# State space in groups of four tiles, mixture with the loop over experts outside

## The edit

State space: four groups of four tiles. Per group TensorE transposes four tiles, multiplies them by one stationary weight of 128 columns (B and C together, 512 moving columns), gets the steps (dt) per tile, the scores of the four tiles, and the spans of the group. C, which then lies on partitions 64 to 127, is copied down by VectorE. Softplus, decays and the tiles' own terms are computed per group, between the projections of other groups; GpSimd's work for the first tiles waits for their group alone.

Mixture: 64 steps, the experts outside (2 to 7, then 0 and 1), pairs of tiles inside, all unrolled. Two experts' split weights are in SBUF at a time; the next expert is split while one is used. Row normalising, transposing, routing and the low-rank products lie between the first steps. Products of the first expert are held in SBUF until the router's weights are there. GpSimd adds the low-rank parts to experts 0 and 1.

```diff
+            def project(g):
+                pe.wait_ge(xT_ready, KC * (g + 1))
...
+                for c in range(KC):
+                    nc.tensor.matmul(ps[:, bc_bank(g), :], w_bc[:, c], xT[:, g % 2, c], start=(c == 0), stop=(c == KC - 1))
+                for u in range(S_GROUP):
                     for c in range(KC):
...
+                        t = g * S_GROUP + u
+                        done = nc.tensor.matmul(ps[:, DT_BANK, t * S_HEADS:(t + 1) * S_HEADS], xT[:, g % 2, c, u * P:(u + 1) * P], w_dt[:, c],
+                                                start=(c == 0), stop=(c == KC - 1))
+                done.then_inc(projected, 1)
...
+            turn_x(0)
+            pe.wait_ge(weights_loaded, WEIGHT_LOADS)
+            project(0)
+            turn_x(1)
+            project(1)
+            score(0)
             pe.wait_ge(loaded, LOADS)
...
+            span(0)
+            turn_x(2)
+            project(2)
+            score(1)
+            span(1)
+            turn_x(3)
+            project(3)
+            score(2)
+            span(2)
+            score(3)
+            span(3)
```

```diff
 # mixture, ScalarE, at the end of each step
+                if 3 <= p < 3 + MATRICES and e + 1 < M_EXPERTS:
+                    weight_high(e + 1, p - 3)
 # mixture, VectorE
+            normalise(0)
+            normalise(1)
+            x_high(0)
+            first_low(GATE)
+            normalise(2)
+            first_low(UP)
+            normalise(3)
+            x_high(1)
+            first_low(DOWN)
+            for s in range(STEPS):
+                if s >= PAIRS + LAG + 1:
+                    add(s - LAG - 1)
+                for f in range(FT):
+                    j = FT * s + f
+                    middle(j)
+                    if j >= 1:
+                        middle_low(j - 1)
+                if s < 3:
+                    x_high(2 * s + 2)
+                    x_high(2 * s + 3)
+                if s < 2:
+                    normalise(2 * s + 4)
+                    normalise(2 * s + 5)
+                if 4 <= s < 10:
+                    route(s - 4)
 # mixture, TensorE
+            turn_x(0)
+            turn_x(1)
+            for s in range(STEPS):
+                widen(s)
+                if s == 0:
+                    route_x(0)
+                    route_x(1)
+                if 1 <= s < 4:
+                    route_x(2 * s)
+                    route_x(2 * s + 1)
+                if s < 3:
+                    turn_x(2 * s + 2)
+                    turn_x(2 * s + 3)
+                if 4 <= s < 7:
+                    fold(2 * (s - 4))
+                    fold(2 * (s - 4) + 1)
+                if s >= LAG:
+                    narrow(s - LAG)
+            for s in range(STEPS - LAG, STEPS):
+                narrow(s)
```

More of the change, by code:

```diff
@@ L1205 @@
 LEVELS = SEQ.bit_length() - 1
+S_GROUP = 4
+S_GROUPS = TILES // S_GROUP
 def state_space(core, staged):
@@ L1303, in turn @@
                 if valid(t + 1):
+                    if isinstance(t, int) and t + 1 in (0, 3):
+                        pool.wait_ge(own_done, S_GROUPS if t + 1 else 1)
                     if started(t, 1):
@@ L1314, in _ @@
             ln.on_scalar(act)
[L1316 to L1330, removed]
@@ new lines, in decays @@
+            def decays(g):
+                act.wait_ge(spans_psum, g + 1)
+                for k in range(2):
+                    levels = slice(k * LEVELS // 2, (k + 1) * LEVELS // 2)
+                    nc.scalar.activation(decay[:, of_group(g), levels].rearrange("p t m h -> p m t h"),
+                                         ps[:, SPANS_BANK + k, 0:LEVELS // 2 * P].rearrange("p (m t h) -> p m t h", m=LEVELS // 2, t=S_GROUP),
+                                         ACT.Exp).then_inc(decay_ready, 1)
@@ L1339, in _ @@
-            for m in range(LEVELS):
-                act.wait_ge(spans_psum, m + 1)
-                nc.scalar.activation(decay[:, :, m, :], ps[:, m, :].rearrange("p (t h) -> p t h", h=S_HEADS), ACT.Exp).then_inc(decay_ready, 1)
+            softplus_tail(1)
+            keep_scores(0)
+            decays(0)
+            keep_xT(2)
+            biased_bc(2)
+            softplus_tail(2)
+            keep_scores(1)
+            decays(1)
+            keep_xT(3)
+            biased_bc(3)
+            softplus_tail(3)
@@ L1343, in turn @@
+            keep_scores(2)
+            decays(2)
+            keep_scores(3)
+            decays(3)
             def turn(t, place, valid):
@@ L1376, in _ @@
[L1376 to L1388, removed]
+            def normalise(g):
+                for t in range(g * S_GROUP, (g + 1) * S_GROUP):
+                    ln.normalise(xn_kept[:, t, :], t).then_inc(xn_kept_ready, 1)
@@ new lines, in shift_c, with soft_steps @@
+            def shift_c(g):
+                dve.wait_ge(bc_ready, g + 1)
+                if g >= 2:
+                    dve.wait_ge(scored, g - 1)
+                nc.vector.tensor_copy(cT[:, g % 2], bc[S_STATE:2 * S_STATE, g % 2]).then_inc(cT_ready, 1)
+            def soft_steps(g):
+                dve.wait_ge(tail_log, g + 1)
+                nc.vector.scalar_tensor_tensor(dt[:, of_group(g)], dt[:, of_group(g)], 0.0, dt_tail[:, of_group(g)], ALU.max, ALU.add).then_inc(soft_step, 1)
+                dve.wait_ge(soft_step, g + 1)
+                dve.wait_ge(rate_ready, 1)
+                nc.vector.scalar_tensor_tensor(dA[:, of_group(g)], dt[:, of_group(g)], -1.0, every(rate), ALU.mult, ALU.mult).then_inc(dA_ready, 1)
@@ new lines, in _ @@
+            normalise(0)
+            normalise(1)
+            dve.wait_ge(weights_loaded, WEIGHT_LOADS)
+            raw_steps(0)
+            shift_c(0)
+            normalise(2)
+            soft_steps(0)
+            raw_steps(1)
+            shift_c(1)
+            dve.wait_ge(loaded, LOADS)
+            own_terms(0)
+            soft_steps(1)
+            decayed_steps(0)
+            normalise(3)
+            raw_steps(2)
+            shift_c(2)
+            own_terms(1)
+            soft_steps(2)
@@ L1390, in turn @@
+            decayed_steps(1)
+            raw_steps(3)
+            shift_c(3)
+            own_terms(2)
+            soft_steps(3)
+            scores_by_level(0, 0)
+            decayed_steps(2)
+            scores_by_level(1, 1)
+            own_terms(3)
+            decayed_steps(3)
             def turn(t, place, valid):
@@ L1415, in _ @@
         def _(pe):
-            def project(t, place, valid):
-                if valid(t + 1):
-                    pe.wait_ge(xn_ready, t + 2)
-                    for c in range(KC):
[L1420 to L1438, removed]
-                        pe.wait_ge(scores_ready, t - 2)
-                    nc.tensor.matmul(ps[:, 6 + place(-1), 0:P], bcT[:, place(-1), 0], bcT[:, place(-1), 1], start=True, stop=True).then_inc(scored, 1)
@@ L1442, in _, with turn_x @@
-            pipeline(pe, project, 1)
-            pe.wait_ge(loaded, LOADS)
-            pe.wait_ge(dA_ready, 1)
-            for m in range(LEVELS):
-                nc.tensor.matmul(ps[:, m, :], spans[:, m], dA[:].rearrange("p t h -> p (t h)"), start=True, stop=True).then_inc(spans_psum, 1)
+            def turn_x(g):
+                pe.wait_ge(xn_kept_ready, S_GROUP * (g + 1))
+                if g >= 1:
+                    pe.wait_ge(xT_ready, KC * g)
+                for c in range(KC):
+                    for u in range(S_GROUP):
+                        done = nc.tensor.transpose(ps[:, XT_BANK + c, u * P:(u + 1) * P], xn_kept[:, g * S_GROUP + u, c * P:(c + 1) * P], ident[:])
+                done.then_inc(xT_psum, 1)
@@ new lines, in score, with span @@
+            def score(g):
+                pe.wait_ge(cT_ready, g + 1)
+                if g >= 1:
+                    pe.wait_ge(scores_ready, g)
+                for u in range(S_GROUP):
+                    tokens = slice(u * P, (u + 1) * P)
+                    done = nc.tensor.matmul(ps[:, SCORES_BANK, tokens], bc[0:S_STATE, g % 2, tokens], cT[:, g % 2, tokens], start=True, stop=True)
+                done.then_inc(scored, 1)
+            def span(g):
+                pe.wait_ge(dA_ready, g + 1)
+                if g >= 1:
+                    pe.wait_ge(decay_ready, 2 * g)
+                for m in range(LEVELS):
+                    k, at = SPANS_BANK + m // (LEVELS // 2), m % (LEVELS // 2)
+                    done = nc.tensor.matmul(ps[:, k, at * P:(at + 1) * P], spans[:, m], dA[:, of_group(g)].rearrange("p t h -> p (t h)"), start=True, stop=True)
+                done.then_inc(spans_psum, 1)
@@ L1451, in turn @@
                     pe.wait_ge(inputs_ready, t + 2)
+                    if isinstance(t, int) and t == -1:
+                        pe.wait_ge(bc_ready, S_GROUPS)
+                    if isinstance(t, int) and t == 0:
+                        pe.wait_ge(scores_ready, S_GROUPS)
+                        pe.wait_ge(dt_raw, S_GROUPS)
                     if started(t, 1):
@@ L1468, in turn @@
```

(220 more changed lines are left out.)

462 lines of the change are left out of this document (241 added, 221 removed).

## The program it belongs to

```python
# state space
B = (x @ B_w.T + B_b).reshape(b, t, N_GROUPS, n)
C = (x @ C_w.T + C_b).reshape(b, t, N_GROUPS, n)
dt = jax.nn.softplus(x @ dt_w.T + dt_b)
dA = jnp.transpose(dtc * A, (0, 3, 1, 2))
A_cumsum = jnp.cumsum(dA, axis=-1)
L = jnp.exp(segsum(dA))
Y_diag = jnp.einsum('bclhn,bcshn,bhcls,bcshp->bclhp', Cc, Bc, L, xdt)
...
Y = (Y_diag + Y_off).reshape(b, t, h, p) + D[None, None, :, None] * xh
return Y.reshape(b, t, d) @ out_w.T + out_b
```

## Where the time went without the edit

| | |
|---|---|
| time, median of 3 runs (lowest, highest) | 1551.05 us (1549.76 to 1553.0) |
| the profiled execution: its time, its span | 1549.3 us, 1547.5 us |
| busy share of the span: TensorE, VectorE, ScalarE, GpSimd | 87%, 66%, 48%, 25% |
| mean granted clock of TensorE | 0.913 |
| state space, from its start to its loop over tiles | about 611 to 705 us |
| state space, loop over tiles | about 705 to 780 us |
| mixture | about 1222 us to the end |
| wait of TensorE from 1272 us on, in the waits by engine | none |

### Profiler output for the unedited kernel

The page is one execution under the profiler, slowest core; times in us unless marked ns, Lnnn a source line. Parts: engine busy times, 40 slices in busy tenths (PEclk is TensorE's granted clock), DMA queues, the critical chain, the costliest instruction groups (busy, mean ns, idle before and its releaser), DMA issues. The chain is left out here.

```text
span 1547.5 us, 29633 instructions
## 1 busy us (share of the span) xinstructions
PE 1350.7 (87%) x10200; PEld 1102.6 (71%) x10200; DVE 1021.3 (66%) x1854; ACT 749.2 (48%) x1553; POOL 394.6 (25%) x488
## 2 busy tenths in 40 slices
PE   4888885499999956979956999999998689999998
PEld 3666663155556543758944888888887679999998
DVE  4777774477777646247866877778777477555555
ACT  1555554177778744230025666676666244333332
POOL 1211210434444100218615222122221145000000
PEclk9999998599999985559987999999999759999999
DMA  3000000444445101100030000000000311000000
GB/s 102 1 0 0 0 1 9 113 123 120 124 117 129 45 7 44 48 0 0 0 127 7 11 10 10 10 14 10 10 10 8 100 44 49 7 7 7 7 7 14
DMA packets 53302, 56.14 MB, mean 36 GB/s; under 512 B 7587, under 2 KB 49155, under 8 KB 50563
## 3 DMA queue, kind: packets, MB, share of 16 engines
q1 hardware_dynamic: 53254, 55.51, 12.8%
HBM read 44.61 MB, written 10.49 MB: 36 GB/s over the span
## 5 line engine op out<-in xcount | busy, mean ns | idle before, releaser
L677 DVE TENSOR_REDUCE fa_neg_max<-psum 128x2 f32<-128x512 f32 x256 | 167.7, 689 | 57.2 <-PE psum L854 56.0
L738 ACT ACTIVATE fa_probs<-psum 128x1024 f32<-128x1024 f32 x128 | 130.3, 1019 | 38.7 <-PE psum L865 35.0
L1491 PE MATMUL psum<-mo_xT_high,mo_w_high 128*128 (+1 forms) x512 | 146.4, 286 | 2.8 <-POOL mo_w_low L2064 2.8
L1491 PE MATMUL psum<-mo_xT_high,mo_w_low 128*128 (+1 forms) x512 | 145.9, 285 | 0.0
L1491 PE MATMUL psum<-mo_xT_low,mo_w_high 128*128 (+1 forms) x512 | 145.8, 285 | 0.0
L854 PE MATMUL psum<-fa_k_stack,fa_q_stack 72*128 72x256 bf16 x512 | 103.9, 288 | 35.6 <-DMA fa_k_stack<-k_parts 34.0
L2105 ACT ACTIVATE mo_silu<-psum 128x256 f32<-128x256 f32 x128 | 49.0, 384 | 171.6 <-PE psum L1491 171.6
L2224 DVE TENSOR_TENSOR mo_mid<-mo_silu,psum 128x256 f32<-128x256 f32 x128 | 53.7, 421 | 87.3 <-ACT mo_silu L2105 87.2
L1608 POOL TENSOR_TENSOR ga_q_scaled<-ga_q,ga_q_inv 128x1024 f32<-128x1024 f32 x32 | 62.1, 1941 | 163.9 <-ACT ga_q_inv L1647 163.9
L1491 PEld LDWEIGHTS psum<-mo_xT_high,mo_w_high 128*128 128x128 f32 x512 | 98.3, 192 | 3.8 <-POOL mo_w_low L2064 2.7
L1491 PEld LDWEIGHTS psum<-mo_xT_high,mo_w_low 128*128 128x128 f32 x512 | 98.4, 192 | 0.0
(11 more groups left out here) (401 smaller groups left out, 3780.8 us busy)
## 6 DMA issues: line engine op xcount, KB each, us to landing
fa_q_stack<-q_parts SPq DMA_DIRECT2D x16, 576.0 KB
fa_k_stack<-k_parts SPq DMA_DIRECT2D x16, 576.0 KB
k_parts<-fa_parts SPq DMA_DIRECT2D x80, 64.0 KB, 2.6
q_parts<-fa_parts SPq DMA_DIRECT2D x48, 64.0 KB, 5.0
x<-in_x SPq DMA_DIRECT2D x4, 512.0 KB, 5.6
fa_context<-in_ctx SPq DMA_DIRECT2D x16, 128.0 KB, 2.2
staged<-in_ga_w_q SPq DMA_DIRECT2D x1, 2048.0 KB, 9.9
ga_ctxT_k<-in_ctxT SPq DMA_DIRECT2D x16, 128.0 KB, 2.2
```

Source lines behind the costliest of these rows:

```text
L677: nc.vector.tensor_reduce(neg_max[:, b, :, h], ps[:, h % 2, :].rearrange("p (q k) -> p q k", q=2), AX.X, ALU.max, negate=True).then_inc(ma ...
L738: nc.scalar.activation(probs[:, g].rearrange("p h k q -> p h (k q)"), ps[:, 2 + 2 * (g % 2):4 + 2 * (g % 2), :], ACT.Exp).then_inc(exp_don ...
L1491: done = nc.tensor.matmul(out, lhsT[i], rhs[j], start=start and k == 0, stop=stop and k == 2)
```

## Expected

TensorE was taken as the bound, at half clock ahead of the state space's loop and full in the mixture's expert loop. 1551 minus 24 (state space) minus 13 (mixture) gave 1514 us, range 1492 to 1534.

## Measured

Run time went down by 4.1%.

The changed kernel took 1488.17 us (median of 4 runs, 1483.99 to 1495.14) against 1552.03 us for the kernel before in the same comparison. The ratio is 0.9591, with a 95% interval of 0.955 to 0.9633: 64 us less. The forecast was 1514 us, with a range of 1492 to 1534.

The account below looks back on a forecast made before the run.

Parts of the forecast that it names:

- TensorE sets the pace in the old projections, at half clock: State space ahead of its loop over tiles: TensorE busy 45 of 45 us, at granted clock 0.50.
- The work and overlap at half clock, 20 us less: State space ahead of its loop: new order at half clock starts the loop near 685 us instead of 705.
- 57 us of products and 12 us around them: State space ahead of its loop: 14 us per four tiles, 57 in all; 6 ScalarE round trips, 6 start and end.
- If the dense 512-column matmuls lift the clock: State space ahead of its loop: up to 40 us less instead of 20; chance one in three, 24 us in sum.
- The mixture's waiting ahead of the first expert, 36 us less: Mixture start: expert loop began about 48 us in; new order needs about 12 us ahead, so 36 go.
- The preamble's work in the stream, 24 us: Mixture's full TensorE stream: takes in routing 10 us, lora 5, transposes 4, cold clock and first-step stalls about 5.
- a cold start: Mixture's first steps in the new order: a cold clock and stalls cost about 5 us more.
- Routing, taken as 10 us: Mixture preamble moved into the stream: 64 weight loads of 332 ns at half clock, some 10 us at full clock.
- the low-rank products, taken as 5: Mixture preamble moved into the stream: 24 lora records, 5 us.
- The steady rate: Mixture's expert loop: TensorE full at 255 records per 30 us; its 2304 records, 271 us, stay.
- The unrolled stream stalling on instruction loading: Mixture's 64 steps: instruction loading or in-order waits cost 0.8 us each, 51 us, giving 1565 us; chance of slower 0.04.

## Looking back

### Why the prediction was wrong

**The main cause of the outcome.** The part of the state space ahead of its loop went from 87.7 to 42.8 us, 45 of the 65 us, because the order in groups lifted TensorE's clock and laid the serial stretch (softplus, spans, decays) beside the projections. What each is worth depends on which is counted first. The kernel before took 87.7 us in this part, with its projections at a granted clock of 0.50 (1.2 GHz). With nothing but four wide products added ahead of the projections, the clock went to 1.00 (2.4 GHz), stayed there through them, and the part took 63.8 us (whole kernel 1551.2 to 1525.8 us). As the added products also delayed the projections by 5.2 us, the clock is worth 24 to 29 us in the old order. The other 16 to 21 us are the grouping: the overlap of the serial stretch and the fewer, larger products, which no run separates. The shape of the B and C products is not shown to matter in the grouped order. Five executions of it took 42.8 us (as changed, mean clock 0.86), 45.1 (64 outputs, 128 columns, 0.79), 46.4 (128 outputs, 128 columns, 0.74), 47.1 (64 outputs, 512 columns, 0.74) and 48.1 us (the code of the first with the mixture of before, 0.71): the same code differs by more than most of the shapes do.

**TensorE sets the pace in the old projections, at half clock: right.** It was busy 67.8 of 72 us at a clock of 0.50, and with the clock lifted the part went from 87.7 to 63.8 us.

**The work and overlap at half clock, 20 us less: too small as far as the runs tell.** The terms themselves, 57 us of products and 12 us around them from 611 us on, give a loop at 680 us and not at 685, and the loop before began at 697.7 us and not near 705. No run had the grouped order at half clock throughout. But with one stationary weight for B and C (C's own values left out), still tile by tile and at 0.50, the part was already 21.6 us shorter and the kernel 19.4, with none of the serial stretch overlapped. An estimate for both together: the grouped code took 42.8 us at a mean clock of 0.86 and 48.1 us at 0.71, and a line through these two gives some 55 us at 0.50, 32 us less than before; the clock would then be worth the last 13. The products of the new part took 34.2 us of TensorE's time, at a mean clock of 0.86, against 57 counted at half clock.

**"If the dense 512-column matmuls lift the clock": the step that failed, in its chance and in its cause.** I gave the rise one chance in three and the part up to 40 us less if it came, 20 if not, and put 24 us in the sum (the chances themselves give 27). It came, and the part shrank by 44.9 us. In the traces the sum missed by 28 us (65.3 against 37): 21 of them are this step, 9 the mixture, and 2 go the other way elsewhere. Long products can lift the clock, as the four added to the kernel before did, but the changed kernel did not need them: with 128 columns, with 64 outputs, and with both, the grouped kernel's clock rose all the same, and the kernels took 1485.4, 1488.8 and 1487.9 us. With products of 128 outputs and 128 columns in both, the clock rose in groups and stayed at 0.50 tile by tile. What decided was the order: runs of like products in groups lifted the clock, the alternation tile by tile did not. Why the old order's stream, as busy as it was, did not lift the clock stays open. A stretch that reads as fully busy can hold very different amounts of work: at a clock of 0.50 the grouped kernel with B and C in products of 64 outputs passed 10 to 14 records in a microsecond, the kernel before 5 to 7, and both were busy for all of it. The count of records alone does not explain the rise either, as in groups with 128 outputs it came at 5 to 8 records in a microsecond. The Trainium skill, "TensorE: Matmul & The Clock Gate", Part 1, says that a clock gate is set from how busy TensorE has been recently. The trace bears out the two levels, but a row of the profile that reads as busy was not enough here: TensorE was busy 66.74 of 68.3 us, from 613.7 to 682 us of the kernel before, at a clock of 0.50.

**The mixture's waiting ahead of the first expert, 36 us less: nearly right.** The first expert product came 40.7 us after the stage's start before and 8.4 us after, 32.3 less; I had read 48 and 12.

**The preamble's work in the stream, 24 us: mis-sized.** The stream from the first expert product to the end grew by 9.9 us only. Busy time by stretch in the changed kernel, from the first expert product on:

```profile
1188.20:1218.20 30.00, 30.00 (x240) 29.63 (x240) 18.70 (x39) 12.19 (x30) 10.64 (x8) 0.94 0.18 52
1218.20:1248.20 30.00, 30.00 (x234) 28.46 (x233) 18.56 (x58) 20.64 (x43) 2.58 (x2) 1.00 0.09 28
1248.20:1278.20 30.00, 30.00 (x256) 30.00 (x256) 24.56 (x57) 11.07 (x31) 4.34 (x3) 1.00 0.09 27
```

And in the kernel before, from its own first expert product:

```profile
1263.40:1293.40 30.00, 27.61 (x198) 27.34 (x199) 25.32 (x50) 18.34 (x44) 25.99 (x20) 0.85 0.35 106
1293.40:1323.40 30.00, 30.00 (x256) 30.00 (x255) 17.95 (x44) 9.49 (x28) 3.83 (x3) 1.00 0.03 10
```

The full rate is 256 records in 30 us. After, the first 60 us hold 474 records, of which 112 are routing (64), low-rank (24) and transposes (24), so 362 of the experts': 150 short of 512, 17.6 us. Before, the first 30 us were 58 short, 6.8 us, through the clock of 0.85 and waits. The difference, 10.8 us, agrees with the measured 9.9. I had charged a cold start to the new order and had not seen that the old one paid it too. Routing, taken as 10 us, and the low-rank products, taken as 5, were about right together: the first has 64 records in 7.5 us, the second 24 in 6.0 us, both overlapping their neighbours:

```profile
L2454 PEld LDWEIGHTS psum<-mo_w_route,mo_xT 128*128 128x128 f32 x64 | 7.5, 192 | 0.0
...
L2467 PE MATMUL psum<-mo_lora_b,mo_lora_a 64*128 64x256 f32 x24 | 6.0, 389 | 0.0
```

Net the mixture gained 22.4 us in the traces, 24.4 in the runs (changed state space alone 1512.6, both 1488.2), against 13 forecast (36 less 24, the two terms, is 12). The steady rate, 255 to 256 records in 30 us, stayed as forecast.

**The unrolled stream stalling on instruction loading: did not happen.** The only wait of TensorE for an expert's product in the changed mixture is 3.8 us for a low part of a weight, ahead of the first one; after that one the trace shows none to the end.

### What to carry to other kernels

A stretch in which TensorE is busy throughout at a granted clock of 0.50 is a find of its own: try a few microseconds of other matmuls ahead of it (here 25 us for one added loop of four products), or an order in runs of like products, before counting columns. Where a change is costed at half clock, work out the whole sum at the other clock too and let the range reach that far; here the case of the lifted clock, 40 us less, was near the 44.9 measured, and the sum held 24. And when work moves into a full stream, subtract what the old start of that stream had itself lost to a cold clock.

### What the runs showed of the hardware

- What ran before can decide the clock: the same stream of short float32 products ran at 0.50 for 68 us in the kernel before, and at 1.00 from 620 to 655 us after four 512-column products, without falling back.
- At half clock, in the stream that alternates tile by tile, B and C from one weight of 128 outputs instead of two of 64 (64 records fewer) made the part 21.6 us shorter, with the clock at 0.50 in both.
- The same grouped state space code took 42.8 us ahead of its loop in one execution and 48.1 us in another, with a mean granted clock of 0.86 and 0.71.
- The changed kernel's times spread more than those of before (1484 to 1495 us against 1550 to 1555 us). The fastest run has the highest mean granted clock, 0.941, but the order does not hold below it: 0.937, 0.934 and 0.935 at 1487, 1489 and 1495 us.
